# State space: five of eight duos of dt\*u\*B scaled by ScalarE and turned by TensorE; expert constants on another queue

**Profiler page.** One profiled execution on the slowest core, in us unless ns is written; L12 is line 12 of the kernel. 1 busy time (PEld: TensorE's weight loads), 2 busy tenths in 40 slices (PEclk: granted clock), 3 DMA queues, 4 the chain that ended last, 5 costly groups with the idle time before them and its releaser, 6 DMA issues. The chain is left out here.

```text
span 4896.9 us, 42306 instructions
## 1 busy us (share of the span) xinstructions
PE 4302.1 (88%) x15255; PEld 2193.5 (45%) x15255; DVE 2598.6 (53%) x3522; ACT 1567.1 (32%) x2879; POOL 1302.3 (27%) x674
## 2 busy tenths in 40 slices
PE   8888888898878999999999999995996898999555
PEld 3554544544533444444444444443563465444222
DVE  6977977977944444444454444442001112566655
ACT  4325325325313333333333333331221111455311
POOL 1542543533632322232223222220332010000000
PEclk9999999999999999999999999996998898899777
DMA  3001001001021111111111111006333201000200
GB/s 123 0 26 61 1 35 52 1 35 44 1 82 50 46 42 41 32 53 32 35 32 56 40 32 40 32 20 227 63 65 98 92 17 51 22 20 18 115 34 17
DMA packets 58752, 230.54 MB, mean 47 GB/s; under 512 B 8448, under 2 KB 10240, under 8 KB 46272
## 3 DMA queue, kind: packets, MB, share of 16 engines
q1 hardware_dynamic: 49824, 207.52, 11.9%
q0 software_dynamic: 8736, 20.45, 2.3%
HBM read 183.38 MB, written 44.56 MB: 47 GB/s over the span
## 5 line engine op out<-in xcount | busy, mean ns | idle before, releaser
L921 POOL TENSOR_TENSOR lat_prob<-lat_prob,lat_inv 128x1024 f32<-128x1024 f32 x256 | 479.5, 1895 | 1348.4 <-DVE lat_inv L957 1348.4
L398 POOL TENSOR_TENSOR ssm_w_in<-ssm_w_in,ssm_c_all 128x1024 f32<-128x1024 f32 x224 | 554.4, 2482 | 459.4 <-PE ssm_y L268 249.3
L268 PE MATMUL ssm_y<-ssm_w_in,ssm_id 128*128 128x512 f32 x1024 | 482.1, 598 | 11.6 <-DVE ssm_w_in L398 7.0
L258 PE MATMUL ssm_dbx<-ssm_diag,ssm_dtuT 128*128 128x256 f32 x1536 | 374.1, 387 | 113.6 <-DVE ssm_w_in L461 110.6
L461 DVE TENSOR_TENSOR_SCAN ssm_w_in<-ssm_work,ssm_dbx 128x512 f32<-128x512 f32 x384 | 442.6, 1200 | 49.7 <-ACT ssm_work L381 37.1
L770 PE MATMUL lat_proj<-lat_probT,lat_kv 128*128 128x512 f32 x1024 | 453.0, 595 | 0.0
L860 ACT ACTIVATE lat_prob<-lat_score,lat_nmax 128x1024 f32<-128x1024 f32 x256 | 285.4, 1115 | 449.4 <-DVE lat_nmax L952 449.3
L963 DVE COPY lat_probT<-lat_turned 128x512 f32<-128x512 f32 x256 | 176.7, 690 | 466.1 <-PE lat_turned L806 466.1
L381 ACT ACTIVATE ssm_work<-ssm_dt,ssm_a 128x512 f32<-128x512 f32 x512 | 331.1, 713 | 263.5 <-DVE ssm_w_in L461 263.5
L258 PEld LDWEIGHTS ssm_dbx<-ssm_diag,ssm_dtuT 128*128 128x128 f32 x1536 | 288.8, 191 | 254.5 <-DVE ssm_w_in L461 175.4
L952 DVE TENSOR_REDUCE lat_nmax<-lat_score 128x1 f32<-128x1024 f32 x256 | 301.3, 1219 | 137.5 <-PE lat_score L794 137.5
(11 more groups left out here) (313 smaller groups left out, 5796.8 us busy)
## 6 DMA issues: line engine op xcount, KB each, us to landing
lat_w_query<-in_lat_query SPq DMA_DIRECT2D x32, 512.0 KB, 3.2
lat_w_rank<-in_lat_rank SPq DMA_DIRECT2D x32, 448.0 KB, 3.3
ssm_c_all<-bc_rows SPq DMA_DIRECT2D x12, 1024.0 KB, 9.7
lat_w_wide<-in_lat_wide SPq DMA_DIRECT2D x32, 384.0 KB, 3.0
lat_fold_o<-folds SPq DMA_DIRECT2D x24, 512.0 KB, 3.6
moe_up_w<-in_moe_up SPq DMA_DIRECT2D x8, 1408.0 KB, 19.8
ssm_w_in<-in_ssm_in SPq DMA_DIRECT2D x5, 2048.0 KB, 9.0
rou_route<-in_route SPq DMA_DIRECT2D x8, 1024.0 KB, 14.4
```

The lines of the kernel that those rows point to most:

```text
L258: mm = pe.matmul(dbx_ps[:, i % 2, t, :, :].rearrange("p n a -> p (n a)"), dtuT[:, n % 2, t, :], diag[:, t, DIAG.index(j), :, :].rearrange( ...
L268: mm = pe.matmul(y_ps[:, n % 2, :], id_sb[:, :], hc[g % 2][:, i, :], start=(j == 0 and i == 0), stop=(j == DUOS - 1 and i == 1))
L398: return eng.tensor_tensor(hc[g % 2], h[g % 2], c_all[:, 2 * j:2 * j + 2, :], ALU.mult)
L921: pool.tensor_tensor(prob[:, q % 2, h, :], prob[:, q % 2, h, :], inv[:, q, h:h + 1].broadcast_to([P, CTX]), ALU.mult).then_inc(scaled, 1)
```

**Timings so far.**

- time, median of 3 (lowest to highest): 4897.79 us (4894.34 to 4902.02)
- the profiled execution: time, span: 4898.7 us, 4896.9 us
- PE, PEld busy share of the span: 88%, 45%
- DVE, ACT, POOL busy share: 53%, 32%, 27%
- mean granted TensorE clock: 0.947

**Reference program.**

```python
proj = jnp.einsum('blh,ph->blp', x, in_proj_w)
h_in, gate = jnp.split(proj, 2, axis=-1)
...
u = jax.nn.silu(hc + conv_b[None, :, None])
...
dt = jax.nn.softplus(jnp.einsum('blr,ir->bli', ts, dt_proj_w) + dt_proj_b)
A = -jnp.exp(A_log)
dA = jnp.exp(dt[..., None] * A[None, None])
dBx = (dt * uT)[..., None] * Bm[:, :, None, :]
_, hstates = jax.lax.associative_scan(combine, (dA, dBx), axis=1)   # h = dA * h + dBx
y = jnp.einsum('blin,bln->bli', hstates, Cm) + D * uT
y = y * jax.nn.silu(gate)
```

**Patch.** Duos 1, 3 and 5 keep the diagonal matrices. For duos 0, 2, 4, 6 and 7, ScalarE multiplies the turned dt\*u by B, which lies on the partitions there, in eight instructions of 128x128 for a duo, and TensorE turns the eight pieces back into PSUM. VectorE makes no inputs and no product with C; GpSimd has all of these. h and h\*C have three buffers for two. In the experts' stage the constants come by ScalarE's queue, TensorE waits at first for the gate's three alone, and the first five gathers don't wait for the copies of x.

```diff
-OWN = (0, 4)
-DIAG = tuple(j for j in range(DUOS) if j not in OWN)
-MINE = (3,)
+DIAG = (1, 3, 5)
+TURN = tuple(j for j in range(DUOS) if j not in DIAG)
+RING = 3
...
             def inputs(g):
                 b, blk, j, n = parts(g)
-                i = rank_pe[g]
-                if i >= 2:
-                    pe.wait_ge(h_ready, 2 * on_pe[i - 2] + 2)
-                if j == DIAG[0]:
+                if g >= 2:
+                    pe.wait_ge(h_ready, 2 * (g - 2) + 2)
+                if j in DIAG:
                     pe.wait_ge(turned, n + 1)
...
+                else:
+                    r = rank[g]
+                    for i in range(2):
+                        pe.wait_ge(scaled, 2 * r + i + 1)
+                        for t in range(TB):
+                            mm = pe.transpose(dbx_ps[:, g % 2, i * BANK + t * P:i * BANK + (t + 1) * P], scaled_sb[:, r % 2, i, t, :],
+                                              id_sb[:, :])
                 mm.then_inc(dbx_ready, 1)
...
                 for g in range(start, start + NBLK * DUOS):
                     blk, j = parts(g)[1:3]
                     if j == 4 and blk + 1 < NBLK:
                         turn(NBLK * b + blk + 1)
-                    if g in mine_pe and mine_pe.index(g) + 2 < len(mine_pe):
-                        inputs(mine_pe[mine_pe.index(g) + 2])
+                    if g + 2 < start + NBLK * DUOS:
+                        inputs(g + 2)
                     if g > start:
                         sums(g - 1)
...
+                def scale(g):
+                    if g % DUOS not in TURN:
+                        return
+                    j, n = parts(g)[2:]
+                    r = rank[g]
+                    act.wait_ge(turned, n + 1)
+                    if r >= 2:
+                        act.wait_ge(dbx_ready, turning[r - 2] + 1)
+                    for i in range(2):
+                        for t in range(TB):
+                            ins = act.mul(scaled_sb[:, r % 2, i, t, :], dtuT[:, n % 2, t, :], bT[:, t, 2 * j + i:2 * j + i + 1])
+                        ins.then_inc(scaled, 1)
+
                 turned_out(NBLK * b)
+                start, end = NBLK * DUOS * b, NBLK * DUOS * (b + 1)
+                scale(start)
                 act.wait_ge(dt_ready, NBLK // 2 * (b + 1))
-                for g in range(NBLK * DUOS * b, NBLK * DUOS * (b + 1)):
+                for g in range(start, end):
                     blk, j, n = parts(g)[1:]
-                    if g % (NBLK * DUOS) >= 3:
-                        act.wait_ge(h_ready, 2 * (g - 2))
+                    if g >= start + RING:
+                        act.wait_ge(h_ready, 2 * (g - RING + 1))
                     for i in range(2):
                         c = blk * NSTATE + 2 * j + i
-                        act.activation(decay[g % 3][:, i, :], dt[:, blk, :], ACT.Exp, scale=a_sb[:, c:c + 1]).then_inc(decay_ready, 1)
+                        act.activation(decay[g % RING][:, i, :], dt[:, blk, :], ACT.Exp, scale=a_sb[:, c:c + 1]).then_inc(decay_ready, 1)
+                    if g + 1 < end:
+                        scale(g + 1)
                     if j == 4 and blk + 1 < NBLK:
                         if n >= 1:
-                            act.wait_ge(dbx_ready, len(DIAG) * n)
+                            act.wait_ge(dbx_ready, DUOS * n)
                         turned_out(n + 1)
...
-                own_inputs(start)
                 for g in range(start, start + NBLK * DUOS):
                     blk, j, n = parts(g)[1:]
                     scan(g)
-                    if g + 1 < start + NBLK * DUOS and (j + 1) % DUOS in OWN:
-                        own_inputs(g + 1)
                     if j == 1 and blk + 1 < NBLK:
                         dt_u(n + 1)
                     if j == 2 and blk:
                         finish(n - 1)
-                    if j - 1 in MINE:
-                        product(dve, g - 1).then_inc(hc_dve, 1)
...
         @block.tensor
         def _(pe):
-            pe.wait_ge(consts_in, CONSTS * 16)
+            pe.wait_ge(gates_in, 3 * 16)
...
             pe.wait_ge(both_ready, 1)
+            pe.wait_ge(consts_in, CONSTS * 16)
...
             pool.wait_ge(table_ready, 1)
             pool.wait_ge(spare_in, 2 * 16)
-            pool.wait_ge(copied, 4 * 16)
...
             for j in range(XG):
                 gather(j)
+            pool.wait_ge(copied, 4 * 16)
```

More of the change, by code:

```diff
@@ L97, in state_space @@
         dt = s.sb("dt", [P, NBLK, SEQ])
-        c_all, b_own = s.sb("c_all", [P, NSTATE, SEQ]), s.sb("b_own", [P, 2 * len(OWN), SEQ])
+        c_all, scaled_sb = s.sb("c_all", [P, NSTATE, SEQ]), s.sb("scaled", [P, 2, 2, TB, P])
+        more = s.sb("more", [P, 4, SEQ])
         diag = s.sb("diag", [P, TB, len(DIAG), P, 2])
@@ L110, in state_space @@
         low, bc_rows = c_all[:, NSTATE - 1, :], c_all[0:BC, NSTATE - 2, :]
-        decay, dbx_own = [work[:, 2 * i:2 * i + 2, :] for i in range(3)], work[:, 6:8, :]
+        decay = [work[:, 2 * i:2 * i + 2, :] for i in range(RING)]
         h, hc = ([w_in_sb[:, k, INNER:].rearrange("p (a n) -> p a n", a=2) for k in ks] for ks in ((0, 1), (2, 3)))
+        h, hc = h + [more[:, 0:2, :]], hc + [more[:, 2:4, :]]
         res = diag[:, :, :, :, :].rearrange("p a j n i -> p (a j n i)")[:, 0:TB * D].rearrange("p (t n) -> p t n", t=TB)
         proj = s.ps("proj", [P, 2, BANK])
-        dbx_ps = s.ps("dbx", [P, 2, TB, P, 2])
+        dbx_ps = s.ps("dbx", [P, 2, 2 * BANK])
         y_ps = s.ps("y", [P, 2, BANK])
@@ L120, in state_space @@
             s.sem(n) for n in ("small_in", "x_in", "x_half", "gate_half", "late_in", "res_in"))
-        bc_stored, stored, own_in = s.sem("bc_stored"), s.sem("stored"), s.sem("own_in")
+        bc_stored, stored = s.sem("bc_stored"), s.sem("stored")
         c_in = [s.sem(f"c_in{c}") for c in range(4)]
@@ L128, in state_space @@
         dt_ready, dtu_ready = s.sem("dt_ready"), s.sem("dtu_ready")
-        decay_ready, dbx_ready, own_ready = s.sem("decay_ready"), s.sem("dbx_ready"), s.sem("own_ready")
-        h_ready, hc_pool, hc_dve, hc_summed = s.sem("h_ready"), s.sem("hc_pool"), s.sem("hc_dve"), s.sem("hc_summed")
+        decay_ready, dbx_ready, scaled = s.sem("decay_ready"), s.sem("dbx_ready"), s.sem("scaled")
+        h_ready, hc_ready, hc_summed = s.sem("h_ready"), s.sem("hc_ready"), s.sem("hc_summed")
         y_taken, y_done = s.sem("y_taken"), s.sem("y_done")
@@ L159, in parts @@
             return g // (NBLK * DUOS), g // DUOS % NBLK, g % DUOS, g // DUOS
[L161 to L170, removed]
+        turning = [g for g in range(ALL) if g % DUOS in TURN]
+        rank = {g: i for i, g in enumerate(turning)}
         block = ctx.enter_context(nc.Block())
@@ L192, in rows @@
                     sp.dma_start(dst, bc_dram[b][r:r + n, :].partition_broadcast(P)).then_inc(sem, 16)
-                for i, j in enumerate(OWN):
-                    rows(b_own[:, 2 * i:2 * i + 2, :], 2 * j, 2, own_in)
                 for c in range(3):
@@ L205, in _ @@
                     sp.dma_start(x_sb[:, :, :], xT[b + 1]).then_inc(x_in, 16)
-                sp.wait_ge(dbx_ready, len(DIAG) * NBLK * (b + 1))
+                sp.wait_ge(dbx_ready, DUOS * NBLK * (b + 1))
                 sp.dma_start(res, x_rows[b]).then_inc(res_in, 16)
@@ L249, in inputs @@
                 b, blk, j, n = parts(g)
-                i = rank_pe[g]
-                if i >= 2:
-                    pe.wait_ge(h_ready, 2 * on_pe[i - 2] + 2)
-                if j == DIAG[0]:
+                if g >= 2:
+                    pe.wait_ge(h_ready, 2 * (g - 2) + 2)
+                if j in DIAG:
                     pe.wait_ge(turned, n + 1)
[L255 to L259, removed]
+                    pe.wait_ge(diag_ready, TB * (b + 1))
+                    for t in range(TB):
+                        mm = pe.matmul(dbx_ps[:, g % 2, 2 * t * P:2 * (t + 1) * P], dtuT[:, n % 2, t, :],
+                                       diag[:, t, DIAG.index(j), :, :].rearrange("p n a -> p (n a)"), start=True, stop=True)
+                else:
[5 more added lines that the diff above has]
+                                              id_sb[:, :])
                 mm.then_inc(dbx_ready, 1)
@@ L265, in sums @@
                     pe.wait_ge(y_taken, n - 1)
-                multiplied(pe, g)
+                pe.wait_ge(hc_ready, g + 1)
                 for i in range(2):
-                    mm = pe.matmul(y_ps[:, n % 2, :], id_sb[:, :], hc[g % 2][:, i, :], start=(j == 0 and i == 0),
+                    mm = pe.matmul(y_ps[:, n % 2, :], id_sb[:, :], hc[g % RING][:, i, :], start=(j == 0 and i == 0),
                                    stop=(j == DUOS - 1 and i == 1))
@@ L297, in _ @@
                 start = NBLK * DUOS * b
-                mine_pe = [g for g in on_pe if g // (NBLK * DUOS) == b]
-                inputs(mine_pe[0])
-                inputs(mine_pe[1])
+                inputs(start)
+                inputs(start + 1)
```

(35 more changed lines are left out.)

**After the run.** New time over old: 1.0039, so close to no change.

The changed kernel takes 4915.48 us (median of 6 runs, 4911.58 to 4926.14) against 4897.08 us for the kernel before (median of 6): ratio 1.0039, 95% interval 1.0028 to 1.0049. It is slower by 18 us; 4968 us was forecast, in a range of 4905 to 5015.

A forecast was written before the change was run, and what follows sets the result against it. VectorE no longer paces; the order of waits between TensorE and ScalarE makes a block about 32.2 us. 28 blocks at +3.2 give +90, four last blocks -6, experts -12: +72, hence 4968 us, range 4905 to 5015.

The forecast's parts named there:

- Some 4 us of idle TensorE: State space, after the turning: TensorE waits some 4 us for ScalarE's copy, decay 5 (1.3 us) and scaling of duo 6 (2.4 us).
- Another 1 to 1.5 us of idling: State space block: TensorE idles 1 to 1.5 us more while scaled duos 6, 7 and 0 follow at 3.7 us each.
- The pitch of the scalings: ScalarE's 40 scalings of 128x128 a block: pitch 0.30 us, 2.4 us a duo, 23 us a block, fitting on average.
- That TensorE hardly changes, at 27.4 us a block: State space: three duos at 1.89 us and five at eight transposes (at most 1.2 us) leave TensorE 27.4 us, before 27.0.
- 28 blocks times the excess: State space: 28 blocks with a turn take about 32.2 us, +3.2 each, +90 us in all.
- The experts' 12 us: Experts' stage: the earlier start and gathers give back some 12 us, a guess from the half idle slice before them.
- The other side: State space: scalings under 0.2 us, deeper ring absorbs waits, block at TensorE's 27.4 us, time 4835 us; chance of faster 0.13.

**Why the prediction missed.**

The direction, and the wait that makes it, were forecast; the size was not. By the traces the state space takes 27.7 us more, the latent stage 2.3 us less and the experts with what follows 10.2 us less. In the middle of each block TensorE turns the next block's dt\*u and right after it asks ScalarE for duo 6, while ScalarE still has the copy of what was turned and a pair of decays before that. Some 4 us of idle TensorE were forecast and 3.2 measured. Another 1 to 1.5 us of idling, forecast while ScalarE scales duos 6, 7 and 0 in a row, is not in the trace: TensorE's sums in between took 3.6 us at half clock and filled it. That this order of requests, not the load, is the main cause of the slower time is shown by moving the turning alone two steps forward in the changed kernel: 4729.0 us against 4915.5, and a block of 23.75 us against 30.7, with the same work on every engine.

- **The pitch of the scalings** (ScalarE's 128x128 products, eight to a duo) was put at 0.30 us from one 310 ns instruction and the overlap of the exponentials. Eight took 2.43 us, one 0.39 us, so the pitch is (2.43 - 0.39) / 7 = 0.29 us. That term held. The Trainium skill (ScalarE: Activation LUTs, "What ACT_TABLE_LOAD costs") has 186 ns + 0.833 ns per element for immediate operands and 93 ns more per pointer operand, an estimate of 386 ns for 128 elements; the trace agrees (median 387 ns).
- **That TensorE hardly changes, at 27.4 us a block, is the step that failed.** It made the excess of a block 3.2 us where 1.7 was measured. I added up the durations of merged rows, 1.88 for a duo's sums and 1.89 for its diagonal inputs, as if the next instruction began at their end. But in the kernel before the sums at 293.06 are followed by the inputs at 294.77: 1.71 us. By starts, sums take 1.72 us, diagonal inputs 1.73, eight transposes 0.87, a turning 0.44: 8 x 1.72 + 3 x 1.73 + 5 x 0.87 + 0.44 = 23.7 us, and with the turning moved two steps forward a block took 23.75. (The turning was put at 0.7 before that run, for a sum of 24.0; 0.7 is the time from its start to that of its copy.) So TensorE had spare time before, too (24.6 of 29.0 by starts), and it made up for part of the wait. The period of the changed kernel is a loop of two parts. From the turned copy to the sums behind duo 0's transposes are 12.3 us, of which ScalarE's row takes 11.3. Behind them stand six sums, three diagonal inputs, two duos of transposes and the turning on TensorE. That is 20.0 us by the prediction's prices, 18.0 by starts with the 0.7 to the copy, and 18.4 as measured. The block was forecast at 32.2 us and measured at 30.7: 1.7 us over the 29.0 before.
- **Slips in the sums** are small beside that. The terms of TensorE's block add up to 27.3 us and not 27.4. With the 4 and the 1 to 1.5 us of idling the block would be 32.4 to 32.9 us, where 32.2 was written. And 4898 + 72 is 4970, not 4968.
- **Durations and starts** differ by 1.88 - 1.72 = 0.16 us in the rows. The Trainium skill (TensorE: Matmul & The Clock Gate, "Single matmul latency") has 166 ns at the full clock on top of the streaming in the latency of one bf16 matmul, and counts spacing apart from latency ("Back-to-back issue gap"). The rows agree in size, but the profile's ends of matmuls are modelled, so they are no independent measurement of it; the starts are what the lesson rests on.
- **28 blocks times the excess** was too many as well. From first turned copy to first turned copy the first batch took 362.9 us against 354.9, 8.0 us more, and the next two 6.6 and 6.9 us more. In the first batch that is about five intervals at 1.7 us: the stretch up to the second copy grew by 3.2 us, that behind the last shrank by 3.2, and the interval between second and third copy took 30.7 us before the change already. The state space cost 27.7 us more in the trace, where 84 had been forecast.
- **The clock** wasn't in the forecast. The granted clock fell to 0.50 with the idle 3.2 us, and the following sums took 3.6 us. With the wait filled by seven needless matmuls, so that the clock held at 1.00, the kernel took 4907.0 us: 8.5 us less, up to 0.5 us a block. It isn't more, as ScalarE's third scaling in a row ends 11.3 us after the copy's start in either case.
- **The experts' 12 us**, a guess for the earlier constants and gathers, came out at 10 us in the trace, and at 13 us with that half of the change alone put into the kernel before (4884.6 us).
- **The other side**, a block at TensorE's own rate, was named but put down to faster scalings. It needed the turning earlier, not anything faster: then the kernel is 3.3% quicker than before. The early turning in the kernel before, without the rest of the change, saved only 43 us (4855.1 us), as VectorE is busy for 27.3 us of a block there. What the change took off VectorE was a real gain (27.3 to 21.9 us a block), kept from showing by the place of the turning.

**What to carry to other kernels.**

When work moves from the pacing engine to another, follow the first request to that engine after each point where it waits in turn for the asker: a circle of two in-order engines can cost the whole row of work between answer and request, however free both are on average (here 11.3 us of ScalarE's row in a block of 30.7). Move the early half of such a pair forward (here the turning, for which the data lay ready two steps before) and look again. Add up a pipelined engine's work from start to start and not from durations.

**What the runs showed of the hardware.**

- VectorE's product with the gate (128x512, all in SBUF) and GpSimd's product with C hold each other up, and the one that starts first isn't slowed. In the kernel before, VectorE's starts 0.24 us ahead and takes 0.69 us, and GpSimd's takes 2.66 us, where other rows of the same block have 2.36. In the changed kernel GpSimd's starts 0.60 us ahead and takes 2.35 us, and VectorE's takes 2.31 us and ends 0.56 us after it. Scans that read PSUM kept their 1.20 us beside the same GpSimd work. This was seen in the traces, and no run took it apart. The kernel before, then the changed one:

```profile
291.40 0.69 DVE L469 TENSOR_TENSOR ssm_gate<-ssm_u,ssm_gate 128x512 f32<-128x512 f32 x1
291.64 2.66 POOL L398 TENSOR_TENSOR ssm_w_in<-ssm_w_in,ssm_c_all 128x1024 f32<-128x1024 f32 x1 [0.94 <-PE ssm_y L268]
```

```profile
298.15 2.35 POOL L422 TENSOR_TENSOR ssm_more<-ssm_more,ssm_c_all 128x1024 f32<-128x1024 f32 x1
...
298.75 2.31 DVE L459 TENSOR_TENSOR ssm_gate<-ssm_u,ssm_gate 128x512 f32<-128x512 f32 x1
```

- One idle stretch of 3.2 us in a loop that is otherwise nearly full was followed by work at a granted clock of 0.50 in every block: the mean over a block between two turned copies is 0.89 in 17 of 24 and 0.94 in 7. In the kernel before TensorE idles for 1.6 and 1.8 us within the block from 269.93 to 298.91, and the clock there is 1.00.
